# Three shared PSUM banks for all short products, and late attention scores over 32 rows per head

## The diff under test

sel_bank becomes a third ring bank, and the selections (qsel, ksel) and turned maxima (turn) become uses of the ring. A table made ahead gives each use the bank that is expected to come free first, and each bank has a semaphore of its own. In the late groups the products read only a head's own 32 rows of Qr, Kf and Qf, without copies of the keys by GpSimd; the order of heads in the maxima becomes 2, 3, 0, 1, and of the four units of maxima in a step the third now stands ahead of the second pair of scores, where it stood behind it. Kf has four buffers instead of two.

```diff
-        return [(g, [(t, 1, S, 0)]) for t in range(T) for g in range(GH)]
+        return [(g, [(t, 1, S, 0)]) for t in range(T) for g in (2, 3, 0, 1)]
...
+HOLD = {"issue": 0.3, "max": 0.65, "turn": 0.45, "out": 0.6, "select": 1.6, "other": 1.2}
...
+def bank_table(order):
+    free, uses, engines = [0.0] * 3, [0] * 3, {"dve": 0.0, "act": 0.0}
+    bank, nth, now = {}, {}, 0.0
+    for use in order:
+        if use == ("out", 3 * GROUPS - 1):
+            k = 1
+        elif use == ("tokens", "slots", 3):
+            k = 0
+        elif use[1] == "quant" and use[0] in ("input", "turned"):
+            k = 1 - QUANT_RING.index((use[0], use[2])) % 2
+        else:
+            k = min(range(3), key=lambda i: free[i])
+        now = max(now + HOLD["issue"], free[k])
+        by_act = use[0] == "qsel" or (use[0] == "ksel" and use[1] >= GROUPS)
+        engine = "act" if by_act else "dve"
+        took = HOLD["select"] if by_act else HOLD.get(use[0], HOLD["other"])
+        engines[engine] = free[k] = max(engines[engine], now) + took
+        bank[use], nth[use] = k, uses[k]
+        uses[k] += 1
+    return bank, nth
...
-        sel_bank = ctx.enter_context(nc.psum_tensor("sel_bank", [P, 512], F32))
         sum_bank = ctx.enter_context(nc.psum_tensor("sum_bank", [P, 512], F32))
-        ring_bank = ctx.enter_context(nc.psum_tensor("ring_bank", [P, 2, 512], F32))
+        ring_bank = ctx.enter_context(nc.psum_tensor("ring_bank", [P, 3, 512], F32))
...
+        def keys_of(n, g):
+            if group_of(n)[0] == "late":
+                return Kf[32 * g:32 * (g + 1), n % NG]
+            return alone[:, n % NG, g]
+        def rows_of(n, g):
+            return slice(32 * g, 32 * (g + 1)) if group_of(n)[0] == "late" else slice(0, P)
...
-                    if u == 2 and select:
-                        keys_alone(n + 2)
...
-                            end = nc.tensor.matmul(dst, Qr[:, i, t * P:(t + 1) * P], alone_of(n)[:, g, 0:w],
+                            end = nc.tensor.matmul(dst, Qr[rows_of(n, g), i, t * P:(t + 1) * P], keys_of(n, g)[:, 0:w],
                                                    start=True, stop=(ph != "cross"))
...
-                            end = nc.tensor.matmul(dst[:, c:c + S - q0], alone_of(n)[:, g, k * P:k * P + m],
-                                                   Qf[:, i, q0:S], start=True, stop=(ph != "cross"))
+                            end = nc.tensor.matmul(dst[:, c:c + S - q0], keys_of(n, g)[:, k * P:k * P + m],
+                                                   Qf[rows_of(n, g), i, q0:S], start=True, stop=(ph != "cross"))
...
+                    side_by_side = group_of(n)[0] == "late"
                     if m < end:
                         maxima(m, mj, last=1)
                     scores(n, j, last=1)
                     if m < end:
                         maxima(m, mj, first=1, last=2)
+                    if side_by_side and m < end:
+                        maxima(m, mj, first=2, last=3)
                     scores(n, j, first=1)
                     if j == 0 and n + 2 < end:
                         select_k(n + 2)
                     if j == 3 and n + 1 < end:
-                        turn_maxima(n + 1, min(n + 3, end))
-                    if m < end:
+                        turn_maxima(n + 1)
+                    if m < end and not side_by_side:
                         maxima(m, mj, first=2, last=3)
...
                     if m < end:
                         maxima(m, mj, first=3)
...
                 if n + 3 < end:
-
-                    pe.wait_ge(sm["qfin_done"], n + 2)
                     select_q(n + 3)
```

More of the change, by code:

```diff
@@ L239, in fill @@
     def fill(n):
-        return sum((maxima_of(n, j) for j in range(4)), []) + maxima_of(n + 1, 0)
+        return sum((maxima_of(n, j) for j in range(4)), []) + maxima_of(n + 1, 0) + [("turn", n), ("qsel", n + 2)]
     def steps(first):
@@ L244, in steps @@
         for n in range(first, end):
+            short = group_of(n)[0] == "cross"
             for j in range(4):
                 m, mj = (n + 1, j + 1) if j < 3 else (n + 2, 0)
-                if m < end:
-                    order += maxima_of(m, mj)
+                units = maxima_of(m, mj) if m < end else []
+                select = [("ksel", n + 2)] if j == int(short) and n + 2 < end else []
+                turn = [("turn", n + 1)] if j == 3 and n + 1 < end else []
+                if short:
+                    order += turn + units + select
+                else:
+                    ahead = 3 if group_of(n)[0] == "late" else 2
+                    order += units[:ahead] + select + turn + units[ahead:]
                 if j == 1 and n > first:
@@ L251, in steps @@
                 order += batch_work(n, j)
-        return order
-    order = START + fill(0) + steps(0) + [("out", LATE - 1)]
+            if n + 3 < end:
+                order.append(("qsel", n + 3))
+        return order
+    order = [START[0], START[1], ("qsel", 0), START[2], ("ksel", 0), START[3], ("qsel", 1), ("ksel", 1)]
+    order += fill(0) + steps(0) + [("out", LATE - 1)]
     for b in range(B):
@@ L257, in ring_order @@
             order += moe_work(b, e)
+            if b == B - 1 and e in SELECTS_IN:
+                order.append(SELECTS_IN[e])
     order += fill(LATE) + steps(LATE) + [("out", 3 * GROUPS - 1)]
@@ L260, in ring_order @@
     return order + [(what, "quant", n) for what, n in QUANT_RING]
+def bank_table(order):
[8 more added lines that the diff above has]
+            k = 1 - QUANT_RING.index((use[0], use[2])) % 2
+        else:
+            k = min(range(3), key=lambda i: free[i])
[7 more added lines that the diff above has]
+    return bank, nth
 RING_ORDER = ring_order()
 RING = {use: k for k, use in enumerate(RING_ORDER)}
+BANK, NTH = bank_table(RING_ORDER)
+LAST_SIDE = [use for use in RING_ORDER if BANK[use] == 2][-1]
 HIGH = {use: k for k, use in enumerate(
@@ L316, in decoder @@
         sums = sb("sums", [P, S])
-        Qr, Kf, Qf = sb("Qr", [P, NG, S], F16), sb("Kf", [P, 2, S], F16), sb("Qf", [P, NG, S], F16)
+        Qr, Kf, Qf = sb("Qr", [P, NG, S], F16), sb("Kf", [P, NG, S], F16), sb("Qf", [P, NG, S], F16)
         Mneg = sb("Mneg", [P, 2, T, P], F16)
         probs = sb("probs", [P, 10, 2 * S])
[L322 to L329, removed]
+        alone = probs[:, 6:10].bitcast(F16).rearrange("p a b -> p (a b)").rearrange("p (i g s) -> p i g s", i=NG, g=GH)
+        def keys_of(n, g):
[4 more added lines that the diff above has]
+            return slice(32 * g, 32 * (g + 1)) if group_of(n)[0] == "late" else slice(0, P)
         diag = sb("diag", [P, 8, 2, P])
@@ L397, in decoder, with bank_of, wait_free @@
         x_loaded = [sem(f"x_loaded{b}") for b in range(B)]
+        bank_free = [sem(f"bank_free{k}") for k in range(3)]
+        def bank_of(use):
+            return ring_bank[:, BANK[use]]
+        def wait_free(eng, use):
+            eng.wait_ge(bank_free[BANK[use]], NTH[use] + 1)
         def slot_bank(b):
@@ L403, in side_bank @@
         def side_bank(b):
-            last = RING["tokens", "slots", 3] % 2
-            return (sel_bank[:], sum_bank[:], ring_bank[:, 1 - last], ring_bank[:, last])[b]
+            return (ring_bank[:, 2], sum_bank[:], ring_bank[:, 1], ring_bank[:, 0])[b]
         def wait_x(eng, ph, b):
@@ L715, in step @@
                     exps(n, j)
+                    if j == 0 and n + 2 < end and group_of(n + 2)[0] != "alibi" and not crossing:
+                        take_k(n + 2)
                     if j == 0 and n not in (0, LATE):
                         take_sums(n - 1)
-                    if j == 0 and n + 2 < end and group_of(n + 2)[0] != "alibi" and not crossing:
-                        take_k(n + 2)
                     for norm in normals_in(n, j):
@@ L819, in take @@
                 def take(dst, what, n):
[L821 to L824, removed]
+                    use = (what, "quant", n)
+                    act.wait_ge(sm["a_ready"], RING[use] + 1)
+                    nc.scalar.activation(dst, bank_of(use).bitcast(BF16)[:, 0:dst.shape[-1]], ACT.Identity)\
+                        .then_inc(bank_free[BANK[use]], 1)
                 def inputs(b):
@@ L989, in take @@
                 what, ph, b = use
-                bank = ring_bank[:, RING[use] % 2]
+                bank = bank_of(use)
                 ready = lambda: dve.wait_ge(sm["a_ready"], RING[use] + 1)
@@ L993, in take @@
                     ready()
-                    nc.vector.tensor_copy(hT[:, b], bank).then_inc(sm["a_free"], 1)
-                    dve.wait_ge(sm["a_free"], CREDIT + RING[use] + 1)
+                    nc.vector.tensor_copy(hT[:, b], bank).then_inc(bank_free[BANK[use]], 1)
+                    wait_free(dve, use)
                     nc.vector.memset(nmax[:, b:b + 1], 0.0).then_inc(sm["e_h"], 1)
@@ L1009, in take @@
                     ready()
```

(82 more changed lines are left out.)

81 lines of the change are left out of this document (38 added, 43 removed).

## The computation

```python
scores = jnp.einsum('bqhd,bkhd->bhqk', Q, K) / math.sqrt(HEAD_DIM)
alpha = jax.nn.softmax(scores, axis=-1)
alpha = jnp.where(causal, alpha, 0)
Y = jnp.einsum('bhqk,bkhd->bqhd', alpha, V)
```

## The kernel as it stood

| | before |
|---|---|
| median of three | 990.3 us (987.46 to 997.22) |
| profiled execution | 986.61 us, its span 984.5 us |
| mean granted TensorE clock | 0.958 |
| PE busy | 844.6 us (86%) |
| DVE busy | 684.8 us (70%) |
| ACT busy | 549.6 us (56%) |
| POOL busy | 386.9 us (39%) |

### Its profile

The page is one execution under the profiler, slowest core; times in us unless marked ns, Lnnn a source line. Parts: engine busy times, 40 slices in busy tenths (PEclk is TensorE's granted clock), DMA queues, the critical chain, the costliest instruction groups (busy, mean ns, idle before and its releaser), DMA issues.

```text
span 984.5 us, 17746 instructions
## 1 busy us (share of the span) xinstructions
PE 844.6 (86%) x7045; PEld 430.0 (44%) x7045; DVE 684.8 (70%) x1534; ACT 549.6 (56%) x797; POOL 386.9 (39%) x411
## 2 busy tenths in 40 slices
PE   2699999999889878999988799989989897999655
PEld 1245555555555445555655333333333332333324
DVE  4777777776565557888898777777777744446597
ACT  3255555565666554545553366656657476678444
POOL 2334344442244452200010556565756540522654
PEclk9999999999999999999998799999999899999857
DMA  9000000001000000000000000000000000000001
GB/s 279 31 1 2 1 1 2 1 1 50 1 2 2 1 1 1 1 1 2 1 1 1 1 2 1 1 1 2 1 1 1 1 1 1 0 0 1 0 1 44
DMA packets 3905, 10.97 MB, mean 11 GB/s; under 512 B 1110, under 2 KB 1622, under 8 KB 3491
## 3 DMA queue, kind: packets, MB, share of 16 engines
q1 hardware_dynamic: 3824, 9.83, 3.1%
HBM read 8.78 MB, written 1.05 MB: 10 GB/s over the span
## 4 chain that ended last, share of the span: by engine, by line
PE 59%; DVE 21%; ACT 8%; issue 5%; POOL 5%; DMA 1%; SPq 0%; POOLq 0%; DVEq 0%; ACTq 0%
PE sum_bank L1585 13%; PE ring_bank L1503 10%; PE pair_bank L1362 8%; DVE Mneg L1067 7%; PE pair_bank L1536 6%; PE sum_bank L1362 4%; PE sel_bank L1362 4%; PE ring_bank L1362 4%; ACT probs L697 2%; POOL ex L491 2%; DVE stats L930 2%; ACT O L649 1%; PE ring_bank L1594 1%; POOL probs L558 1%; PE pair_bank L1766 1%
## 5 line engine op out<-in xcount | busy, mean ns | idle before, releaser
L1067 DVE TENSOR_REDUCE Mneg<-ring_bank 128x1 f16<-128x512 f32 (+3 forms) x576 | 313.0, 577 | 97.3 <-PE ring_bank L1503 59.6
L697 ACT ACTIVATE probs<-pair_bank 128x1024 f32<-128x1024 f32 (+2 forms) x256 | 240.4, 969 | 119.0 <-PE pair_bank L1536 54.1
L506 POOL TENSOR_TENSOR probs<-Kf,c 128x2048 f16<-128x2048 f16 (+1 forms) x32 | 68.8, 2151 | 179.3 <-DVE Kf L1058 118.1
L550 POOL TENSOR_TENSOR diag<-probs,seen 128x256 f32<-128x256 f32 x128 | 92.7, 729 | 95.2 <-ACT probs L697 94.2
L1503 PE MATMUL ring_bank<-stage,Qr 128*128 128x512 f16 x256 | 97.7, 402 | 28.0 <-DVE Mneg L1067 20.5
L1503 PE MATMUL ring_bank<-probs,Qr 128*128 128x77 f16 (+4 forms) x512 | 99.2, 256 | 20.3 <-DVE Mneg L1067 13.3
L1585 PE MATMUL sum_bank<-probs,Vone 128*9 128x128 f32 (+4 forms) x1024 | 90.3, 436 | 1.5 <-ACT probs L697 1.0
L483 POOL TENSOR_TENSOR rstd<-rstd,half 128x4 f32<-128x4 f32 x24 | 24.3, 1012 | 148.8 <-DVE rstd L942 148.6
L755 ACT ACTIVATE probs<-pair_bank 128x512 f32<-128x512 f32 x72 | 42.6, 594 | 62.3 <-PE pair_bank L1362 62.3
L1536 PE MATMUL pair_bank<-Qf,stage 128*128 128x512 f16 x256 | 76.6, 384 | 0.5 <-ACT probs L697 0.5
L506 POOL TENSOR_TENSOR stage<-Kf,c 128x2048 f16<-128x2048 f16 x16 | 57.6, 3600 | 45.2 <-PE sum_bank L1362 31.3
(11 more groups left out here) (279 smaller groups left out, 1704.7 us busy)
## 6 DMA issues: line engine op xcount, KB each, us to landing
stage<-w_split_dram SPq DMA_DIRECT2D x1, 2304.0 KB, 15.3
w<-w_down_dram SPq DMA_DIRECT2D x1, 1152.0 KB, 5.0
x<-x_in_dram SPq DMA_DIRECT2D x4, 256.0 KB, 3.8
out_dram<-x SPq DMA_DIRECT2D x4, 256.0 KB, 2.1
c<-k_dram SPq DMA_DIRECT2D x1, 641.0 KB, 6.2
diag<-pen_in_dram SPq DMA_DIRECT2D x1, 616.0 KB
w<-penT_in_dram SPq DMA_DIRECT2D x1, 616.0 KB
we<-w_slots_dram SPq DMA_DIRECT2D x1, 576.0 KB, 16.2
```

The lines of the kernel that those rows point to most:

```text
L506: nc.gpsimd.tensor_tensor(alone_of(n)[:, :, 0:kw], Kf[:, n % 2, 0:kw].unsqueeze(1).to_broadcast([P, GH, kw]), c16[:, K_HEAD:K_HEAD + GH].u ...
L550: nc.gpsimd.tensor_tensor(diag[:, u], probs[:, u].rearrange("p (r c) -> p r c", r=2)[:, :, k * P:(k + 1) * P], seen[:].unsqueeze(1).to_bro ...
L697: nc.scalar.activation(probs[:parts, (i * units + u) % slots].rearrange("p (a b) -> p a b", a=2)[:, :, 0:width], pair[:, :, 0:width], ACT. ...
L1067: last_part = nc.vector.tensor_reduce(Mneg[:, i % 2, t:t + tiles, 32 * g + M_ROW], bank[:, c:c + tiles * w].rearrange("p (t k) -> p t k", ...
```

## Expected

With no engine full in the late groups, TensorE and VectorE were taken to hold each other up through two banks. 38 us there plus 3 us for key spreading, earlier stages 0: 990.3 - 41, about 950; predicted 951 us, 934 to 974.

## Measured

Change in run time: -4.5%.

| | before | after |
|---|---|---|
| median | 990.3 us (3 runs); 992.3 us with the fourth, run beside the kernel after (987.46 to 997.22) | 947.65 us (942.58 to 951.16, 4 runs) |
| ratio to before, 95% interval | | 0.9546 (0.9479 to 0.9613) |
| profiled execution | 986.61 us, span 984.5 us | 947.38 us, span 945.5 us |
| mean granted TensorE clock | 0.958 | 0.940 |
| PE busy | 844.6 us | 802.0 us |

Ratios and their intervals leave out executions over 1.5% above the fastest of their kernel, while medians and ranges hold them all.

A forecast was written before the change was run, and what follows sets the result against it.

The forecast's parts named there:

- The two hold each other up through two banks: Late groups: no engine full; maxima wait 43.3 us for TensorE in 180 us, its products 15.4 us for banks.
- called the bank a help: Late groups: third bank and third unit ahead of the sums give VectorE work while TensorE sums; no size of its own.
- Pairs side by side, 3.4 us less TensorE time per group, 2.4 us less per group: Late groups: 32-row products pair up, saving 3.4 of TensorE's 6.7 us; group from 15.2 to some 12.8 us, handovers remaining.
- 2.4 us times 16 is 38 us: Late stage: each of 16 groups shortens from 15.2 to some 12.8 us, together 38 us.
- GpSimd's spreading of keys, 3 us at the start of the stage: Start of late stage: GpSimd's key copies, 3.6 us each, end on the path only there; 3 us more gained.
- 0 with 5 us either way: Earlier stages: sharing the third bank with selections about cancels, a bank held until ScalarE comes against a spare one.
- The strongest rival: Late groups: less busy TensorE loses clock, its 10 us take 18; kernel about 1035 us; slower by over 1%: chance 0.05.

## Review

### Why the prediction was right

The time was forecast at 951 us and measured at 947.65 us, a gain of 39 us (41 in its sum) and of 42.7 us from 990.3 us. The sum was right; how it was made up was not, and that it came out so near is in part luck.

**The main cause is the third bank for the units of maxima.** With everything of the change but the third unit of maxima ahead of the scores, the kernel took 946.65 us; with the maxima then kept to two banks, all else the same, it took 991.81 us, no faster than before (ratio 0.9984, 0.9947 to 1.0022). With the selections and turned maxima on a bank of their own, so that the maxima again had two, it took 990.56 us. With three shared banks and products over all 128 rows, so that no late product ran beside another, it took 955.79 us. TensorE fills a bank, VectorE reduces it; in the first group VectorE stood still four times for 0.20 to 0.27 us with two banks, and with three it ran its 19 reductions without a pause.

**"The two hold each other up through two banks" was right, and under-used.** The prediction read VectorE's idle time ahead of the maxima (43.3 us in 180 us) and TensorE's wait for banks (15.4 us), but gave the gain to the products and called the bank a help. The bank accounts for 34 of the 42.7 us, if the absence of GpSimd's copies, the place of the third unit and the four buffers of Kf count for nothing. The place of the third unit was tried (946.65 us with it put back); the other two were there as well in the runs without the shared bank, and no gain was (990.56 and 991.65 us). The bank with the copies kept was not run.

**"Pairs side by side, 3.4 us less TensorE time per group, 2.4 us less per group" had nearly the size and half the cause.** A clean late group, one with no new batch row beside it, went from 15.16 to 13.02 us, 2.14 us. Of it 1.05 us is the bank's (14.11 us with all rows) and 1.09 us the products'; over the 15 late groups behind the first it was 13.7 and 10.5 us. In the whole kernel the side-by-side products are worth about 8 us (955.79 against 947.65 us, four runs each), and that depends on neighbours on different rows: with the heads in the order 0, 1, 2, 3 it took 954.99 us. With two banks the 32 rows brought the kernel nothing, 991.65 us. A clean group became 0.69 us shorter there, but TensorE's spare time turned into a wait for banks (25.7 us ahead of the products for maxima, 15.4 before), and over those 15 groups the granted clock was 0.93 instead of 0.98.

The Trainium skill, "TensorE: Matmul & The Clock Gate", Part 3, says that products on different groups of rows start about 4 ns apart and overlap; the trace agrees that they overlap, with three that start at the same 0.01 us and take 0.39 us, and does not resolve the 4 ns. The Trainium skill, "TensorEngine Tiling (Array Packing)", section "PSUM Bottleneck", warns that tiling speeds TensorE but not what empties PSUM; the trace agrees, since VectorE is busy for 10.89 of the group's 13.02 us, as it was for 11.19 of 15.16.

**"2.4 us times 16 is 38 us" was too much.** It priced every group as a clean one: its 15.2 us is a quarter of a stretch of 60.7 us that holds fewer than four groups, one of them of 19.77 us, and the mean before was 15.95 us. The 15 late groups behind the first gained 24.18 us, 1.6 us each. The largest loss was in a group that also brings in a batch row: it took 20.97 us at a granted clock of 0.76, where it had taken 19.19 us at 1.00. Two other long groups did follow, from 19.77 to 18.15 and from 20.34 to 17.79 us.

**"GpSimd's spreading of keys, 3 us at the start of the stage" is not borne out.** With the copies gone but the bank not shared, the stretch from the last cross group to the first late one took 216.91 us and, with the third unit put back too, 214.47 us, against 216.26 us before: between 0.7 us lost and 1.8 us gained, one profile each.

**The earlier stages, where sharing the third bank was to cancel ("0 with 5 us either way"), were the other miss.** The kernel gained 9.6 us up to the last cross group (4.85 us up to the end of the first group, about 0.5 us of which is an earlier start: TensorE's first product began at 13.02 us instead of 13.54), and nothing with the selections apart. Maxima run in the alibi and cross groups as well, and the bank that was kept for a few selections per group was free for them most of the time: from the first product of a use to the end of its reading it was held for about 66 of 189 us in the alibi groups and 42 of 109 us in the cross groups. What the earlier stages gave unforeseen made up for most of what the late groups fell short of; this is the luck in the sum.

**The strongest rival, a loss of clock in the late groups that would end at 1035 us, was half right.** Over the 15 late groups behind the first the mean granted clock went from 0.98 to 0.95. It fell to 0.76 in the group that lost 1.78 us, but did not cost the 45 us that would have turned the outcome.

### What to carry to other kernels

When two engines wait for each other through a pair of buffers, price the buffer first: a third one gave about 34 us here, and a faster producer without it gave nothing. A bank that serves a few rare uses can do more in the common ring, with an order worked out ahead: 947.65 us against 990.56 us here. Running small products side by side paid the kernel here only once the engine that makes them had become the limit again, and more with neighbours in the program on different rows.

### What the runs showed of the hardware

A change between 32-row and 128-row products of 16 bits took about 0.1 us. After a 32-row unit of maxima the 128-row selection started 0.32 us later, in 9 of the 10 such places from 570 to 790 us; after a 128-row one 0.22 us later. Ahead of the sums nothing of the kind shows: they started 0.32 us after the 32-row products at 668.28 us, and before the change 0.31 us after the 128-row one at 688.87 us. The timeline of TensorE, after the change and then with all rows:

```profile
676.36 0.39 PE L1557 MATMUL ring_bank<-Kf,Qr 32*128 32x512 f16 x1
676.68 0.39 PE L1412 MATMUL ring_bank<-Qh,c 128*128 128x512 f16 x1
```

```profile
677.49 0.39 PE L1557 MATMUL ring_bank<-Kf,Qr 128*128 128x512 f16 x1
677.71 0.38 PE L1412 MATMUL ring_bank<-Qh,c 128*128 128x512 f16 x1
```

The sums before the change:

```profile
689.18 1.05 PE L1585 MATMUL sum_bank<-probs,only_sum 128*9 128x512 f32 x8
```

The granted clock was lower with 32 rows for the same work. Its records hold full speed (1.00) and half (0.50) alone, so the values between are means. From the first late mark to the last it was 0.95 after the change and 0.98 with all rows (columns as in the stretches above). Four profiles of other runs with 32 rows have 0.93 to 0.97 there, the kernel before 0.98.

```profile
562.27:777.36 215.09, 177.00 (x1986) 66.67 (x1981) 163.35 (x306) 144.23 (x175) 96.28 (x152) 0.95 0.01 1
```

```profile
558.54:784.15 225.61, 213.46 (x1986) 86.29 (x1984) 163.62 (x306) 148.51 (x176) 96.61 (x153) 0.98 0.01 1
```

TensorE was busy for 177.0 of 215.1 us in the one and 213.5 of 225.6 us in the other. Whether the rows or the greater idle time lowered the clock was not tried.
